# Attention scores of a pair of key blocks, written by TensorE in two separately ordered steps

### What does this kernel compute?

```python
q = apply_rope(heads(layernorm(x) @ Wq))              # B=2, T=8192, 16 heads x 64
k = apply_rope(heads(layernorm(x) @ Wk))
v = heads(layernorm(x) @ Wv)
k_full, v_full = concat(k, lat_k @ W_lk), concat(v, lat_v @ W_lv)   # 8 latent keys more
scores = einsum('bhtd,bhsd->bhts', q, k_full) / 8
scores = where(mask, scores, -inf)     # a key is seen up to the end of the query's page of 16
attn = softmax(scores)
x = x + einsum('bhts,bhsd->bhtd', attn, v_full).reshape(B, T, C) @ W_out
x = x + experts(layernorm(x))          # top 2 of 8, 1024 -> 2048 -> 1024
```

### What was edited?

For units of keys, the step S is cut in two: S writes slot 0, and a new step T writes slot 1. In the simulation S waits only for the exponential that empties slot 0, and for the step that wrote the unit before; T waits for S and for the exponential that empties slot 1. Each has half the cost of the former step and the first rank, so other items can be ordered between them. On the chip, each step waits for its loads and its own slot. The unit of the latent keys uses slot 0 alone, as it did.

```diff
@@ reckon()
-            old = [(("S", NUMBER["key", io, po, 16 * io + 14]), 0)]
+            old = [(("T", NUMBER["key", io, po, 16 * io + 14]), 0)]
...
-        for h in HALVES[u]:
-            if before[h] is not None:
-                cost.append((before[h], -1))
+        if before[0] is not None:
+            cost.append((before[0], -1))
         if u:
-            cost.append((("S", u - 1), 0))
-        put(("S", u), "PE", len(HALVES[u]) * n * 0.42, *cost)
+            cost.append((("T" if UNITS[u - 1][0] == "key" else "S", u - 1), 0))
+        put(("S", u), "PE", n * 0.42, *cost)
+        if kind == "key":
+            put(("T", u), "PE", n * 0.42, (("S", u), 0), *([(before[1], -1)] if before[1] else []))
...
-            put(("E", u, h), "ACT", ns + (...), (("S", u), -1 if HALVES[u] == (0, 1) and h == 0 else 120), *more)
+            put(("E", u, h), "ACT", ns + (...), (("T" if h else "S", u), 120), *more)
...
-            rank[item] = (0 if kind == "S" else 1 if kind == "N" else 2 if kind == "A" else
+            rank[item] = (0 if kind in ("S", "T") else 1 if kind == "N" else 2 if kind == "A" else
...
-                now_mode = x[0] if x[0] == "S" else "F"
+                now_mode = "S" if x[0] in ("S", "T") else "F"
@@ TensorE's program
-                elif kind == "S":
+                elif kind in ("S", "T"):
...
-                    for h in HALVES[u]:
+                    for h in (0,) if kind == "S" else (1,):
                         if slot_before[u, h] is not None:
                             pe.wait_ge(S["a_exp"], nth[slot_before[u, h]])
```

More of the change, by code:

```diff
@@ L211, in reckon @@
                 more = [(("A", KEYU[KEYN[u] - NPB]), 100)]
-            put(("E", u, h), "ACT", ns + (100 if kind == "key" and (kb + h) // 4 < NRAW else 0), (("S", u), -1 if HALVES[u] == (0, 1) and h == 0 else 120), *more)
+            put(("E", u, h), "ACT", ns + (100 if kind == "key" and (kb + h) // 4 < NRAW else 0), (("T" if h else "S", u), 120), *more)
             before[h] = ("E", u, h)
@@ L420, in build_nc @@
     for x in order["PE"]:
-        if x[0] == "S":
-            for h in HALVES[x[1]]:
+        if x[0] in ("S", "T"):
+            for h in (0,) if x[0] == "S" else (1,):
                 sco[x[1], h] = len(sco) + 1
```

### Where does the old version spend its time?

The page is one execution under the profiler, slowest core; times in us unless marked ns, Lnnn a source line. Parts: engine busy times, 40 slices in busy tenths (PEclk is TensorE's granted clock), DMA queues, the critical chain, the costliest instruction groups (busy, mean ns, idle before and its releaser), DMA issues. The chain is left out here.

```text
span 2479.0 us, 66148 instructions; the slowest of 8 cores (2428.4 to 2479.0 us)
## 1 busy us (share of the span) xinstructions
PE 2108.8 (85%) x28296; PEld 1444.7 (58%) x28304; DVE 1143.7 (46%) x2058; ACT 1565.8 (63%) x1942; POOL 369.6 (15%) x522
## 2 busy tenths in 40 slices
PE   3789897999998999998777777479899999999960
PEld 1335453455444564444444444269899999999960
DVE  3657687545453453444100000554545544544626
ACT  0115682878887888887999999225455555556540
POOL 2212012111102110102100000133111111111115
PEclk9989999999999999999999999769899999999985
DMA  9968777563345643344722222259788888889889
GB/s 167 196 166 204 204 229 254 157 165 102 112 146 135 150 118 104 105 135 134 152 81 78 72 77 61 86 132 170 128 140 141 146 145 137 140 139 157 138 255 295
DMA packets 151185, 362.65 MB, mean 146 GB/s; under 512 B 32496, under 2 KB 47216, under 8 KB 148720
## 3 DMA queue, kind: packets, MB, share of 16 engines
q0 software_dynamic: 72128, 189.57, 40.0%
q1 hardware_dynamic: 78768, 168.86, 22.3%
HBM read 412.66 MB, written 71.57 MB: 195 GB/s over the span
## 5 line engine op out<-in xcount | busy, mean ns | idle before, releaser
L1106 ACT ACTIVATE prob<-ps 128x1024 bf16<-128x1024 f32 (+3 forms) x1024 | 820.5, 923 | 126.8 <-PE ps L914 105.6
L914 PE MATMUL ps<-qsl,kseg 64*128 64x512 bf16 (+3 forms) x2560 | 411.3, 356 | 103.7 <-ACT prob L1106 86.2
L1429 DVE TENSOR_TENSOR hid<-hid,ps 128x1024 bf16<-128x1024 bf16 x256 | 312.7, 1222 | 321.0 <-ACT hid L1128 321.0
L1128 ACT ACTIVATE hid<-ps 128x1024 bf16<-128x1024 f32 x256 | 261.9, 1023 | 275.4 <-PE ps L1035 275.4
L934 PEld LDWEIGHTS ps<-vseg,prob 128*128 128x128 bf16 x8704 | 306.4, 98 | 154.8 <-issue 117.2
L934 PE MATMUL ps<-vseg,prob 128*128 128x65 bf16 x8704 | 373.6, 195 | 14.7 <-DVE prob L1238 10.4
L1238 DVE TENSOR_TENSOR prob<-prob,mask_sb 128x256 bf16<-128x256 bf16 x512 | 138.8, 287 | 421.8 <-ACT prob L1106 412.5
L914 PEld LDWEIGHTS ps<-qsl,kseg 64*128 64x128 bf16 x2560 | 115.9, 93 | 361.5 <-ACT prob L1106 172.1
L1106 ACT ACTIVATE prob<-ps,rate 128x1024 bf16<-128x1024 f32 (+1 forms) x256 | 262.6, 1085 | 78.2 <-PE ps L914 77.0
L1029 PE MATMUL ps<-xtm,ring 128*128 128x0 bf16 x4096 | 275.0, 221 | 23.3 <-DVE xtm L1411 13.2
L861 PE MATMUL ps<-xb,wk_sb 128*128 128x512 bf16 x1024 | 259.6, 391 | 20.2 <-issue 5.2
(11 more groups left out here) (159 smaller groups left out, 1431.9 us busy)
## 6 DMA issues: line engine op xcount, KB each, us to landing
ring<-wuvy POOLq DMA_DIRECT2D x192, 512.0 KB, 6.5
vseg<-v_scr SPq DMA_DIRECT2D x160, 260.0 KB, 4.0
kseg<-k_scr SPq DMA_DIRECT2D x160, 256.0 KB, 3.1
xs<-xr SPq DMA_DIRECT2D x64, 512.0 KB
v_scr<-vsb POOLq DMA_DIRECT2D x32, 520.0 KB, 6.1
xb<-xt POOLq DMA_DIRECT2D x16, 1024.0 KB, 12.3
k_scr<-rot_sb POOLq DMA_DIRECT2D x128, 128.0 KB, 4.8
x<-xr SPq DMA_DIRECT2D x16, 512.0 KB, 4.3
```

The lines of the kernel that those rows point to most:

```text
L914: m = pe.matmul(pS[h][:, hd, cols(u)], kseg[64 * hd:64 * (hd + 1), s % NKV, k0:k0 + 128], qsl[64 * hd:64 * (hd + 1), P % NQS, cols(u)])
L1106: a.activation(out, pS[h][:, :, cols(u)], AF.Exp, scale=scale).then_inc(S["a_exp"], 1)
L1128: a.activation(hid[:, c, h, :, :], ps[2 * (v % 2)][:, :, :], AF.Silu).then_inc(S["a_si"], 1)
L1429: v.tensor_tensor(part, part, ps[2 * (u % 2) + 1][:, :, :], ALU.mult).then_inc(S["d_h"], 1)
```

### How long did it take before?

| | |
|---|---|
| time, median of 3 runs | 2505.34 us (2480.47 to 2607.53) |
| time of the profiled execution | 2482.13 us |
| its span, slowest core | 2479.0 us |
| TensorE busy over the span | 2108.8 us (85%) |
| ScalarE busy over the span | 1565.8 us (63%) |
| VectorE busy over the span | 1143.7 us (46%) |
| spans of the eight cores | 2428.4 to 2479.0 us |
| granted TensorE clock, mean of each core | 0.951 to 0.957 |

### What did the forecast say?

The prediction took TensorE as the limit from 434 to 1178 us and ScalarE from 1178 to 1550 us. Its terms, 30 - 10 - 15 - 15 - 5, gave 15 us less; it forecast 2475 us, range 2425 to 2525.

### Did it help?

The kernel now needs 1.4% more time.

The kernel became slower: 2518.43 us median (2511.63 to 2754.32, 20 runs) against 2481.63 us (2471.31 to 2668.65, 20 runs), a ratio of 1.014 with a 95% interval of 1.0119 to 1.0161. The ratio leaves disturbed runs out, on both sides.

The account below looks back on a forecast made before the run.

Parts of the forecast that it names:

- the case that was named as the strongest against it: Scores always first break nearly all 384 pairs at 0.11 us, no projection leaves the saturated stretch: about 2525 us; over 2% slower: 0.15.
- Two steps cost about 0.11 us more a pair, 30 us in all: Early stage, tiles 0 to 2: some 270 split pairs cost 0.64 us each instead of 0.53, adding 30 us.
- Half of the idle time and 15 us of hidden waiting come back, 25 us: Early stage: half of TensorE's 13 and 8 idle us returns (10), plus 0.1 us on perhaps 150 pairs (15).
- Projections slide into TensorE's idle time of the late stage, 15 us: Last tile: earlier scores and projections moved into TensorE's 90 idle us recover about 15 of ScalarE's 34 idle us.
- In the late stage filling TensorE's wait buys nothing, and at most ScalarE's 10 idle us come back: From 1178 to 1550 us ScalarE runs without a gap, so filling TensorE's 0.44 us wait gains at most 5 us in the sum.

### Why was the prediction wrong?

The change lets other work stand between the two halves of a pair of scores, each half now being a step of its own for TensorE. The prediction was 2475 us, a small gain; the kernel took 2518.43 us beside 2481.63, 36.8 us more. The time lies in the range given (2425 to 2525), and near the 2525 us of the case that was named as the strongest against it. That nearness is luck: the case had each of 384 pairs pay 0.11 us and no projection moved, while 298 pairs were broken, at 0.17 us, and projections did move. Nor does the forecast follow from its own sum, which is 15 us less: from the 2482.13 us of the profiled execution that gives 2467 us, and 2475 is only 7 less.

The main cause of the loss: in the second and third of the four query tiles (tiles 1 and 2), which TensorE bounds, 254 of 320 pairs of scores are broken up by other work between their halves. The scores then fall into 500 groups where they were 322, and each group more costs TensorE one more way into matmuls of 64 rows and one more out to matmuls of 128 rows. The traces show 43 us more of this switching there. With pairs broken in the first three tiles and not one projection moved, the kernel was slower by 1.8% (2530.87 against 2491.43 us), and its tiles 1 and 2 took 771 us where the same order with joined pairs and the same waits took 741. The Trainium skill states in "TensorEngine Tiling (Array Packing)", section Key Properties, that a change of tiling mode drains TensorE. The traces agree: from the last matmul of a group, its columns counted off, to the first of the next, the median is 0.10 us from projections or values on 128 rows to scores on 64, 0.10 to 0.11 us from scores to either, and 0.003 us from values to projections, both on 128 rows. The kernel's own simulation charges 0.1 us for each switch, which is right; but it takes scores first whatever that costs.

- "Two steps cost about 0.11 us more a pair, 30 us in all": this step failed, in its size. It took 0.32 + 0.32 us for two halves against 0.53 us for a pair, and so counted the way out of the scores but not the way back in, which lengthens the group ahead of the second half: the values took 0.59 us to the next start where they had taken 0.51. Measured were 0.17 us a pair in the changed kernel (43 us over 254) and 0.19 us with nothing but the breaking (46 us over 238). The number of pairs was well judged, 254 in tiles 1 and 2, with 44 more in tile 0.
- "Half of the idle time and 15 us of hidden waiting come back, 25 us": this failed outright. Waiting in tiles 1 and 2 rose, from 76 to 95 us. The wait inside the pair is filled, but new ones arise: in the changed kernel the second half behind the values starts 0.28 us after them on average where 0.10 us is the mere switch (108 times, 19 us), as its slot is still being read.
- Put at nothing without a reason: the second half's own waits. As a step of its own it waits for the queries and for the keys and values too, and where it has to wait for its slot it starts 0.144 us after the exponential that empties it, in place of 0.055 us. With the old order in tiles 1 and 2 and no pair broken there, these waits alone took the tiles from 732 to 741 us and waiting from 76 to 86 us.
- "Projections slide into TensorE's idle time of the late stage, 15 us": they slid, 43 us of them, and the sign was wrong. The idle time lies late in tile 3, but the value and key projections are wanted at its start, where ScalarE then stood for 19 us. Leaving them over costs tile 3 27 us with split pairs, and 18 to 25 with joined ones. It isn't a gift to tiles 1 and 2 either, which shed 32 us and still grew by 30. ScalarE's 34 idle us, from which the step was argued, weren't all the last tile's either: 10 of them lie before 1080 us, where that tile began.
- "In the late stage filling TensorE's wait buys nothing, and at most ScalarE's 10 idle us come back", 5 us in the sum: this held. Split there alone, tile 3 took 467 us against 474. The whole kernel gained nothing (0.9991 of the time), as the second halves' own waits cost tiles 1 and 2 as much.
- Not foreseen: tile 0, where TensorE isn't full, gains 9 us by the split.

By terms, in us: tile 0 -9; tiles 1 and 2 +43 switching, +19 waiting (some 10 of it may be the own waits), -32 projections left over; tile 3 +20; together 41, as the mean span of the cores shows. What is not settled is why the projections are late: by the first rank of the scores, by TensorE's being slower in the plan, or by another edit of the change, which in the simulation has the exponential of the first slot ready only 0.12 us after its half's end (the -1 in the diff, now 120). No run takes the last by itself. Rejoining the pairs in the changed order was to tell the first two apart, but brought 61 us of waiting of its own in tiles 1 and 2 (2558.79 us in all, 2.8% above the kernel before). Nor was the changed order run with second halves that wait for their slot alone.

### What carries over to other kernels?

Before work is put between two equal steps of a full TensorE, price the round and not the step: take the distance between the starts of the whole cycle with and without the break, since the group ahead of a switch grows too. A wait of TensorE inside a pair is worth filling only where TensorE's time is short and the filler costs less than the wait; where ScalarE was the limit it bought 7 us of 474, and where TensorE was the limit the switches were paid in full. Idle time at the end of a stage takes no work whose result is needed at its start.

When a step is cut in two, look at what the second part now waits for, and compare with a kernel that has the cut and the old order. Here that kernel was 9 us slower in tiles 1 and 2, which would else be put down to noise or to the new order.

### What did the runs show of the hardware?

The price of a switch was nearly the same both ways, and after matmuls of either length. Into scores on 64 rows, TensorE needs 0.10 us after matmuls of 512 columns and 0.10 us after those of 65 columns (medians, from the last matmul's start with its columns at 2.4 GHz counted off); out of scores it needs 0.10 to 0.11 us into either. Within one row form, values to projections, it was 0.003 us. Matmuls of 65 columns follow each other every 0.031 us, where their columns make 0.027; in a group of 16 that is 0.06 us, and whoever counts from the group's first start takes it for a part of the switch. With 270 broken pairs in three tiles, and the second halves' own waits, the kernel was 1.8% slower.

How soon TensorE starts after an exponential ends depends on how many waits the half has: 0.055 us with the wait for the slot alone, 0.144 us where the waits for the loads stand ahead of it. Both are medians, the first over some 1500 second halves in tile 3 of the kernel before, the second over its 228 first halves there that waited behind values, and over 1641 second halves of the run with pairs broken in tiles 0 to 2 alone.
